# Recurrent layer and two-of-four expert FFN on 8 cores: order of the x loads, place of the expert choice, time of the low-rank weight load

**Trace summary.** The page is one execution under the profiler, slowest core; times in us unless marked ns, Lnnn a source line. Parts: engine busy times, 40 slices in busy tenths (PEclk is TensorE's granted clock), DMA queues, the critical chain, the costliest instruction groups (busy, mean ns, idle before and its releaser), DMA issues.

```text
span 1866.6 us, 24715 instructions; the slowest of 8 cores (1858.0 to 1866.6 us)
## 1 busy us (share of the span) xinstructions
PE 1728.5 (93%) x8723; PEld 761.2 (41%) x8896; DVE 942.5 (50%) x1126; ACT 419.6 (22%) x513; POOL 120.9 (6%) x197
## 2 busy tenths in 40 slices
PE   2719999999999999999999999999999999999998
PEld 1304444443434444434344444444444444444443
DVE  2419393939486776758261532624426245162452
ACT  1203233323233332322220211202112112121120
POOL 2231010000000000023100000000000000000000
PEclk9759999999999999999999999999999999999999
DMA  9995212212131312099943012021130210301102
GB/s 180 176 127 130 91 68 91 69 68 69 57 102 49 106 47 72 35 124 132 199 82 124 34 57 102 1 102 57 49 110 1 91 68 11 142 6 68 68 1 91
DMA packets 108680, 151.97 MB, mean 81 GB/s; under 512 B 73872, under 2 KB 74000, under 8 KB 106512
## 3 DMA queue, kind: packets, MB, share of 16 engines
q1 hardware_dynamic: 30240, 115.47, 17.3%
q0 software_dynamic: 78320, 34.92, 16.5%
HBM read 143.33 MB, written 41.94 MB: 99 GB/s over the span
## 4 chain that ended last, share of the span: by engine, by line
PE 80%; issue 10%; DVE 4%; DMA 2%; POOL 2%; ACT 1%; DVEq 0%; SPq 0%; ACTq 0%; POOLq 0%
PE ps L504 24%; PE ps L525 24%; PE ps L425 16%; PE ps L460 10%; PE ps L475 2%; PE ps L436 2%; POOL W_in L310 2%; DVE tb L806 1%; DMA braw<-b_stk 1%; DMA xld<-x 1%; PE ps L367 1%; DVE hb L797 1%; ACT sz L608 1%; DVE ub L813 0%; PE ps L375 0%
## 5 line engine op out<-in xcount | busy, mean ns | idle before, releaser
L425 PE MATMUL ps<-xnT,W_in 128*128 128x512 bf16 x1994 | 474.4, 382 | 3.9 <-issue 1.1
L504 PE MATMUL ps<-xnT,WiT 128*128 128x512 bf16 x1993 | 460.9, 380 | 7.4 <-POOL Bst L333 4.2
L504 PEld LDWEIGHTS ps<-xnT,WiT 128*128 128x128 bf16 x2048 | 191.5, 98 | 246.2 <-issue 32.0
L425 PEld LDWEIGHTS ps<-xnT,W_in 128*128 128x128 bf16 x2048 | 187.7, 98 | 230.2 <-issue 34.1
L525 PE MATMUL ps<-WoTb,hw 128*128 128x512 bf16 x1000 | 224.9, 379 | 1.4 <-issue 0.2
L460 PE MATMUL ps<-W_out,ych 128*128 128x512 bf16 x1003 | 222.2, 379 | 1.1
L847 DVE TENSOR_TENSOR st<-ps,st 128x1024 f32<-128x1024 f32 x32 | 39.2, 1225 | 342.5 <-ACT ps L633 342.5
L630 ACT ACTIVATE u<-ps 128x2048 bf16<-128x2048 f32 x64 | 120.1, 1877 | 386.4 <-PE ps L475 386.4
L834 DVE TENSOR_TENSOR hw<-u,w1r 128x2048 bf16<-128x2048 bf16 x64 | 78.4, 1226 | 207.3 <-ACT u L630 207.3
L838 DVE SCALAR_TENSOR_TENSOR vv<-ps,w2r 128x2048 bf16<-128x2048 f32 x64 | 146.7, 2292 | 40.7 <-PE ps L475 40.7
L525 PEld LDWEIGHTS ps<-WoTb,hw 128*128 128x128 bf16 x1024 | 99.6, 98 | 120.7 <-issue 1.8
(11 more groups left out here) (87 smaller groups left out, 954.4 us busy)
## 6 DMA issues: line engine op xcount, KB each, us to landing
xld<-x SPq DMA_DIRECT2D x60, 512.0 KB, 3.7
xnT<-xnT SPq DMA_DIRECT2D x16, 1024.0 KB, 5.8
s_scr<-ss SPq DMA_DIRECT2D x32, 512.0 KB, 2.6
st<-s_scr SPq DMA_DIRECT2D x32, 512.0 KB, 3.6
xt<-x SPq DMA_DIRECT2D x32, 512.0 KB, 4.5
out<-xt SPq DMA_DIRECT2D x32, 512.0 KB, 2.6
W_in<-w_in POOLq DMA_DIRECT2D x32, 256.0 KB, 13.9
WiT<-wi_t POOLq DMA_DIRECT2D x32, 256.0 KB, 7.8
```

The costliest lines, as they stand in the source:

```text
L425: i = e.matmul(bank(XZ[q % 3]), W_in[:, c:c + 128], x[:, kc * T:(kc + 1) * T], start=(kc == 0), stop=(kc == KC - 1))
L504: i = e.matmul(P[g % 2][:, j * 512:(j + 1) * 512], WiT[:, c:c + 128], x[:, kc * T:(kc + 1) * T], start=(kc == 0), stop=(kc == KC - 1))
```

**Old kernel.**

- time, median of 3 runs: 1874.02 us (1868.46 to 1985.41)
- profiled execution: time, span of its slowest core: 1868.12 us, 1866.6 us
- spans of the 8 cores: 1858.0 to 1866.6 us
- TensorE matmul busy: 1728.5 us (93%)
- VectorE busy: 942.5 us (50%)
- ScalarE busy: 419.6 us (22%)
- GpSimd busy: 120.9 us (6%)

**Task.**

```
xn = layernorm(x)
# recurrent part, D_INNER 2048, D_STATE 64
xi, z = split(xn @ W_in)                    # 1024 -> 2 x 2048
delta, B_raw, C_raw = split(xi @ W_xp)      # 2048 -> 1 + 64 + 64
B, C  = B_raw @ W_B, C_raw @ W_C            # 64 -> 2048
a     = exp(-exp(A_log) * softplus(delta))  # one decay per token
h_t   = a_t * h_(t-1) + B_t * xi_t          # scan over 4096 tokens
s     = ((C * h + D * xi) * silu(z)) @ W_out
# feed-forward part, 4 experts, each Wi plus a low-rank term of rank 4
w     = softmax(xn @ Wg.T + bg), the two largest kept
base  = xn @ Wi.T                           # 1024 -> 4096
out   = sum over kept e: w_e * relu(base + (xn @ A_e.T) @ B_e.T) @ Wo.T
x + s * silu(out)
```

**Modification.** It has three parts. SyncE issues the first two x loads of step s + 1 ahead of the four result stores of step s, where they came after them. The expert choice, four calls of gating in pieces 1, 3, 5 and 7 of the last recurrent step, is made in one go in decay_out of the last step, which VectorE runs during the out-projection of the step before. The low-rank weights are loaded twice, into Bst1 and Bst2 over the place of Wxp, by GpSimd right behind the weight loads of the first step and ahead of its copies of scan columns, and masked in place at the start of its step 1; braw goes away, and the buffers xt move.

```diff
--- before.py
+++ after.py
@@ -134,7 +134,11 @@
     top[0] = p0 + 40 * 1024
     ss = [at(f"ss{i}", DM, F32) for i in range(2)]
     xnb = [at(f"xnb{i}", DM, BF16) for i in range(2)]
+    a_WX = top[0]
     Wxp = at("Wxp", 16 * 129, BF16)
+    Bst1 = at("Bst1", NG * 128, BF16, a_WX)
+    Bst2 = at("Bst2", NG * 128, BF16, a_WX + 2048)
+    a_WE = top[0]
     WBC = at("WBC", DI, BF16)
     WproBC = at("WproBC", KC * 128, BF16)
     p_end1 = top[0]
@@ -143,13 +147,12 @@
     u1 = at("u1", 4 * T, BF16)
     vv = at("vv", 4 * T, BF16)
     st = [at(f"st{i}", DM, F32) for i in range(2)]
-    xt = [at(f"xt{i}", DM, F32) for i in range(2)]
-    Bst1 = at("Bst1", NG * 128, BF16)
-    Bst2 = at("Bst2", NG * 128, BF16)
     lr = at("lr", T, BF16)
     w1r = at("w1r", T, BF16)
     w2r = at("w2r", T, BF16)
-    braw = at("braw", NG * 128, BF16)
+    assert top[0] <= a_WX
+    top[0] = a_WE
+    xt = [at(f"xt{i}", DM, F32) for i in range(2)]
     assert max(top[0], p_end1) <= nc.sbuf_usable_end, (top[0], p_end1, nc.sbuf_usable_end)
 
     es = contextlib.ExitStack()
@@ -256,7 +259,8 @@
                 n = 8
                 for s in range(NS):
                     if s + 1 < NS:
-                        for _ in range(8 if s + 2 < NS else 4):
+
+                        for _ in range(min(len(loads), 18 + 8 * s) - n):
                             x_load(n)
                             n += 1
                         xnT_store(s + 1)
@@ -312,7 +316,14 @@
                 for q in range(2):
                     e.dma_start(out=W_out.rearrange("p (kc m) -> p kc m", m=1024)[:, 8 * q:8 * q + 8, :],
                                 in_=wout_v[:, 8 * q:8 * q + 8, :]).then_inc(wout_in, 16)
+                e.wait_ge(fold_mm, KC)
+                e.dma_start(out=Bst1[:], in_=bstk_d).then_inc(braw_in, 16)
+                e.dma_start(out=Bst2[:], in_=bstk_d).then_inc(braw_in, 16)
                 for s in range(NS - 1):
+                    if s == 1:
+                        e.wait_ge(braw_in, 32)
+                        e.tensor_scalar(Bst1[:], Bst1[:], cc[:, 0:1], None, op0=ALU.mult)
+                        e.tensor_scalar(Bst2[:], Bst2[:], cc[:, 1:2], None, op0=ALU.mult).then_inc(bs_done, 1)
                     for mc in range(MC):
                         e.wait_ge(h_done, MC * s + mc + 1)
                         if s:
@@ -324,13 +335,8 @@
                         k = 2 * i + j
                         e.dma_start(out=WiT[:, k * 1024:(k + 1) * 1024].rearrange("p (kc m) -> p kc m", m=128),
                                     in_=wit_v[:, :, k * 128:(k + 1) * 128]).then_inc(wa_in[i], 16)
-                e.wait_ge(bc_mm, MC * NS)
-                e.dma_start(out=braw[:], in_=bstk_d).then_inc(braw_in, 16)
                 e.wait_ge(out_mm, 4 * (NS - 1))
                 e.dma_start(out=WoTa.rearrange("p (fc m) -> p fc m", m=1024), in_=wot_v[:, 0:8, :]).then_inc(wo_in[0], 16)
-                e.wait_ge(braw_in, 16)
-                e.tensor_scalar(Bst1[:], braw[:], cc[:, 0:1], None, op0=ALU.mult)
-                e.tensor_scalar(Bst2[:], braw[:], cc[:, 1:2], None, op0=ALU.mult).then_inc(bs_done, 1)
                 e.wait_ge(out_mm, 4 * NS)
                 for q in range(2):
                     e.dma_start(out=WoTb.rearrange("p (fc m) -> p fc m", m=1024)[:, 8 * q:8 * q + 8, :],
@@ -680,6 +686,9 @@
                     if s:
                         e.wait_ge(a_done, s)
                     e.tensor_tensor(dsm[4][:], dsm[0][:], dsm[3][:], op=ALU.add).then_inc(sp_done, 1)
+                    if s + 1 == NS:
+                        for part in range(4):
+                            gating(part)
                     e.wait_ge(ar_mm, s + 1)
                     if s >= 2:
                         e.wait_ge(h_done, MC * (s - 1))
@@ -784,8 +793,6 @@
                                 stats(4 * (s + 2) + STAT_AT[mc], "s")
                             if mc - 1 in GATE_AT:
                                 gate_copy(4 * (s + 1) + GATE_AT[mc - 1])
-                        elif mc in (1, 3, 5, 7):
-                            gating(mc // 2)
 
                         e.wait_ge(bx_done, c + 1)
                         e.wait_ge(arep_done, s + 1)
```

**Estimate beforehand.** TensorE, busy 93% of the span, was taken to bound the kernel, so only its waits could be won. From about 1871 us, -10 - 4 - 5 + 3 = -16 us gave 1855 us, range 1842 to 1869.

**Effect.** Faster: a run takes 1.3% less time than it did.

| | before | changed |
|---|---|---|
| time, median of 4 runs | 1872.38 us (1868.46 to 1985.41) | 1845.35 us (1841.94 to 1896.89) |
| profiled execution: time, span of its slowest core | 1868.12 us, 1866.6 us | 1845.91 us, 1844.4 us |
| spans of the 8 cores | 1858.0 to 1866.6 us | 1839.4 to 1844.4 us |

The ratio of changed to before is 0.9866, 95% interval 0.9839 to 0.9893: faster by 1.3%, about 25 us (0.0134 of 1870), 20 to 30 us by the interval. One run of each kernel, the highest, was disturbed on one die and is left out of the ratio.

What follows compares the result with a forecast made beforehand.

Steps and rivals of the forecast that it cites:

- the sum: Whole kernel: -10 - 4 - 5 + 3 = -16 us, from about 1871 to 1855 us.
- The mechanism: Recurrent stage and border of the stages: TensorE's own work stays, so the change wins only what TensorE waits there.
- The x loads, forecast at 10 us: Start of recurrent steps: TensorE's waits of 0.93 and 1.07 us at B and C go, 5 x 2 = 10 us.
- The expert choice, forecast at 4 us: Last recurrent step: the 3.01 us wait goes, and about 1 us of slow matmuls behind it.
- The estimate of 9 us for its operations: Out-projection ahead of the last step: some twenty short expert-choice operations, 9 us, fit where VectorE stands 15.90 us.
- The low-rank weights, forecast at 5 us: Border of the stages: TensorE's 4.2 us wait goes, and about 1 us of slow matmuls behind it.
- The row read: Profile row for the border of the stages, which gave TensorE's wait as 4.2 us.
- the last two terms: Last step and border of the stages: 4 us from the expert choice and 5 us from the low-rank weights.
- The cost in the first step, forecast at 3 us: First step, GpSimd's queue: two more transfers between the W_out loads and first column copies add together 3 us.
- The feared 35 us behind a W_out load: First step: the two transfers get room only once a W_out load drained; VectorE waits 35 us more, 1890 us total.

**Why the prediction was right, and where its terms were off.**

The forecast was 1855 us, within 1842 to 1869, faster by less than 2%; 1845.35 us was measured, a ratio of 0.9866, some 25 us less where the sum said 16. The time lies 3 us from the lower end of the range. The mechanism was right: TensorE's own work is the same, and the time came out of its waits in the recurrent stage. The main cause is the order of SyncE's transfers. With the two x loads put ahead of the stores and nothing else changed, the kernel took 1850.05 us where the kernel before took 1865.82 on the same chip, a ratio of 0.991 (0.9877 to 0.9942); the other two parts together, without it, gave 0.9961 (0.9943 to 0.998); the change as a whole 0.9866.

- **The x loads, forecast at 10 us, brought 14.9.** This is the term that was mis-sized most. It was counted as TensorE's first two waits for B and C of a step (0.93 and 1.07 us in step 2), taken for five steps. The pieces of steps 2 to 6 went from 358.2 to 343.3 us on the mean core, 3.0 us a step. A late block sets VectorE back by some 3 to 4 us, and it stays behind for several pieces. On the slowest cores, TensorE's waits for B and C in these five steps fell from 12.2 us to 3.3, by 8.9, so the 10 us was near for this wait. But the pair of step 2 did not repeat as it was counted: the early waits of the five steps sum to about 7 us, and later ones made up part of the rest. The step that was missing is TensorE's wait, ahead of the transposes, for VectorE's copies of the gate logits, which the sum did not have at all: it fell from 9.2 us to 5.2, by 4.0. The other 2 us are not in listed waits.
- **It was the first of the two blocks that came late.** With one load ahead instead of two the steps were equally short (343.2 us), and the kernel took 1845.43 us: what held TensorE up was the first block, wanted by the layernorm within 4 us of the step's start. By the program, the store ahead of it waits on SyncE for an eviction, and in the trace the load was issued only behind the last store. The Trainium skill, page "DMA: Bandwidth & Descriptors", section "Anatomy of one DMA — SWDGE (gpsimd) path", says that the wait on a semaphore happens on the issuing sequencer and the DMA engines only consume their queues; the trace agrees, as the first x load of the second step was issued at 212.54 us, behind the last store, and the layernorm began at 218.28.
- **The expert choice, forecast at 4 us, shortened the last step by 5.6** (67.7 to 62.1 us on the mean core), and it cost nothing in the out-projection, which stayed at 28.5 us. On the slowest core, whose last step was 5.2 us shorter, TensorE's waits in it were 3.7 us; another 1.1 lies in matmuls that ran slowly after the longest, 4.70 us for sixteen against 3.63. The estimate of 9 us for its operations was 7.4.
- **The low-rank weights, forecast at 5 us, gave 4.4 us at the border on the slowest core of before and 0.8 on the mean core** (the border runs from the last out-projection's first matmul to the first of the feed-forward stage). The row read was that of the core where the wait was longest; there six of the eight cores did not wait for Bst at all, and one waited 1.4 us. On the slowest core the matmuls behind the wait cost 1.5 us more (32 in 8.56 us, against 7.07 with no wait ahead), where 1 was forecast.
- **The step that was unsound is that the last two terms were added as if each stood alone.** With only the choice moved the kernel took 1866.33 us, ratio 0.9996; with only the weights moved 1866.15 us, ratio 1.0001 (1865.82 before, on the same chip). Before, Bst was ready at 896.6 to 907.1 us, by core, and TensorE came to the border at 900.6 to 905.5 (29.2 us after the start of its last out-projection). Part of a shorter last step is then lost to a wait: with the choice alone the border grew from 30.0 to 32.5 us on the mean core and to 36.6 us on one, behind a 24 us landing of a small load that stood behind the WiT loads. Together the two gave 0.9961. The sum holds only because the change made both.
- **The cost in the first step, forecast at 3 us, could not be told from nothing.** The first out-projection begins at 183.0 us against 181.3 on the mean core. With the two loads issued after the copies of scan columns it began at 182.8 us and the kernel took 1845.74 us, so the 1.7 us are hardly theirs. The start of this out-projection ranges over 4 to 12 us from core to core within one execution of the kernels here, and what sets that spread was not looked for. The feared 35 us behind a W_out load did not come: the issues took 0.56 and 0.57 us with no wait ahead of them. The data landed 41 to 45 us after issue, which cost nothing, as it is wanted only in the second step.

On the mean core the errors partly cancelled: the x loads brought 4.9 us more than forecast and the choice 1.6, the low-rank weights 4.2 less, and the cost of 3 us is not seen as such. That the sum came out as near as it did is in part luck.

What stays open: the intervals of the timed ratios are 0.25 to 0.65% wide, so that x loads (0.9%) and the other two (0.4%) add to 1.3% is shown within some 8 us, and the split by steps rests on one profiled execution of each kernel. It accounts for 20 us on the mean core and 22 on the slowest, not for 25. The kernel before took 1865.82 and 1869.79 us in the two sets beside the experiments, and the changed kernel with one load ahead, and with the low-rank loads later, took 1845.43 and 1845.74 there: 20 and 24 us less. What sets the difference between the sets of the kernel before was not looked for. The 2 us of the five steps that are in no listed wait were not traced.

**What to carry to other kernels.**

A queue that issues in order delays whatever stands behind a waiting entry: put the loads that the next phase wants first ahead of the stores that wait for this phase's end, if their buffers are already free. When two waits end close together at one border, each can hide part or all of the other, so test them together before either is called worthless. Price a late input by all the waits in the stretch that follows it, not by the first, and read a border wait on every core before taking the slowest core's for all.

**What the runs showed of the hardware that was not expected.**

The speed lost after a wait of TensorE was larger than counted, and it was larger after longer waits. Busy time, granted clock (PEclk, third value from the end) and DMA of core 7 with the expert choice alone, around its border wait of 7.22 us:

```profile
889.00:895.00 6.00, 6.00 (x30) 2.74 (x28) 0.00 (x0) 0.75 (x1) 0.00 (x0) 1.00 1.03 180
895.00:902.00 7.00, 0.48 (x3) 0.00 (x0) 0.00 (x0) 1.02 (x1) 5.54 (x2) 0.71 0.80 194
902.00:907.00 5.00, 4.30 (x11) 1.54 (x12) 0.00 (x0) 0.00 (x0) 2.79 (x4) 0.50 0.60 104
907.00:912.00 5.00, 5.00 (x22) 2.13 (x21) 0.00 (x0) 0.00 (x0) 0.00 (x0) 0.88 1.08 231
```

The clock was 1.00 (2.4 GHz) before the wait and 0.50 (1.2 GHz) in the first 5 us after it; the first 31 matmuls took 9.53 us, where 32 took 7.07 us with no wait ahead of them in the kernel with choice and weights both moved. So 7.2 us of waiting cost nearly 10. In the kernel before, the wait of 4.2 us at the border cost 1.5 us in the 32 matmuls behind it (8.56 us, granted clock 0.66 in the 5 us from 907), and the wait of 3.0 us in the last step 1.1 us in 16 (4.70 against 3.63); behind a wait of 1.07 us the next eight took 1.90 us, as they did without one.

The time to landing of a small transfer on GpSimd's queue depended on what stood before it. The load of b_stk, 256 KB as it lands, took 24.7 us from issue to landing behind the WiT loads in the kernel before (slowest core; 14.5 to 24.7 over the cores), and 41 to 45 us behind W_out in the changed kernel. Issued after the column copies of the first step, with no load close before them on that queue, the two of them took 4.0 to 5.0 us (median of the two, by core). The same page of the Trainium skill, in the same section, gives 2.0 us plus bytes over 436,000 per transfer, an estimate of 2.6 us here. The trace does not agree where other loads stand before it, and comes within 1.4 to 2.4 us where none do.
